# Four graph layers on eight cores: softmax shifts placed as 16-bit rows, layer norm roots on ScalarE, a shorter ELU, no count

### What is the reference?

```python
x = layernorm(x + L0(x, adj)); x = layernorm(x + L1(x, adj))     # attention from dot products, 4 heads
x = layernorm(x + L2(x, adj)); x = layernorm(x + L3(x, adj))     # attention from sums, 1 head and 4 heads

def L2(h, adj, W, a):                                            # L3: per head, W[h] is 128 x 32, mask is adj alone
    Wh = h @ W
    e = leaky_relu((Wh @ a1)[:, :, None] + (Wh @ a2)[:, None, :], 0.2)
    e = where((adj > 0) | eye, e, -inf)                          # L3: -9e15, so a row without neighbours takes the mean
    return elu(softmax(e, -1) @ Wh)

def layernorm(x): return (x - mean(x)) / sqrt(var(x) + 1e-5)
```

### What was edited?

- **Row term.** The query's own term leaves the row: the maximum is taken without it where possible, and the shift becomes max(0.2 x best, 0.8 x query + best). VectorE writes it in a high and a low bf16 part into `parts`. TensorE (4 matmuls with the 16-bit identity) and ScalarE (one copy of 33 rows) place it in all four heads, in place of SyncE's DMA in heads 1 to 3; `sel` is bf16 with 33 rows. `query_rows`, `rows_high`, `row_low` and `heads_rows_low` are gone, with their waits.
- **Count.** The 16 matmuls that counted each query's neighbours, and VectorE's comparison after them, are gone; rows without neighbours are found from the maximum. The fall-back is a sum of the values over all nodes (4 matmuls in place of 16) that GpSimd multiplies by the flag.
- **Roots.** ScalarE takes the root as a logarithm and an exponential, in place of GpSimd's addition and power, except in layer 1's first half.
- **ELU.** exp, then max(h, 0) + x, then + min(exp, 1), less the constant 1 that the norm removes: one operation of ScalarE fewer. Layer 2's first half has its exponential before the last step's.
- **Transposes.** The transpose of the first half into layer 3 stands behind layer 2's last weighing. In layer 3 a finished half is turned back two steps later than before.

```diff
--- before.py
+++ after.py
@@ -60,17 +60,22 @@
...
+PLACE_NEXT = {11: (1, 0), 15: (1, 1), 23: (2, 0), 30: (2, 1), 39: (3, 0), 46: (3, 1)}
 MAX_FIRST = {0: 4, 1: 5, 2: 6, 3: 7}
...
-ROWS_AT, VALUES_AT, QUERIES_AT, PLACE_AT = 0, 1, 2, 6
+VALUES_AT, QUERIES_AT, PLACE_AT = 1, 2, 6
 FALLBACK_AT = 9
-ROW_SHIFT, ROW_HIGH, ROW_LOW = 0, 32, 64
+ELU3 = 15
+ROOTS1 = (3, 6)
+LOW = 32
+PLACED = LOW + 1
 W3 = D + 1
...
@@ -321,6 +326,9 @@
...
+        def place_bank(layer, n, c):
+            return bank_of(layer, c, "place") if n == 0 else 5 - c
...
@@ -365,8 +373,8 @@
...
                 sp.wait_ge(s_ev["hrow"], ev("hrow", 3, c))
-                for kind in range(3):
-                    sp.dma_start(row_d[kind, :, cut(c)], rowp[:, kind, cut(c)].bitcast(F32)).then_inc(s_stored[kind], 16)
+                for kind in range(2):
+                    sp.dma_start(row_d[kind, :, cut(c)], rowp[:, kind, cut(c)]).then_inc(s_stored[kind], 16)
...
@@ -375,31 +383,13 @@
...
                 need(sp, s_score[3], TILES * (n - 1))
-                for kind in range(1, 4):
-                    sp.wait_ge(s_stored[kind], 16 * 2)
+                sp.wait_ge(s_stored[1], 16 * 2)
                 sp.dma_start(si8[3][n], row_d[1, n:n + 1, :].to_broadcast([P, NODES])).then_inc(s_si8[n], 16)
-                for k, at in enumerate((ROW_HIGH, ROW_LOW)):
-                    sp.dma_start(rows_of[3][n][at:at + 1, :].bitcast(F32), row_d[2 + k, n:n + 1, :]).then_inc(s_rows[n], 16)
-            def place_shift(n, c):
-                sp.wait_ge(s_shift[3], 2 * n + c + 1)
-                for it in blocks(c):
-                    sp.dma_start(rows_of[3][n][ROW_SHIFT:ROW_SHIFT + 1, it * P:(it + 1) * P].bitcast(F32),
-                                 nshift[:, n % 2, it:it + 1]).then_inc(s_place[n][c], 16)
-            sp.wait_ge(s_half[2], 2)
-            sp.wait_ge(s_zero, 1)
             load_keys(1)
-            for c in range(2):
-                sp.wait_ge(s_ev["hrow2"], ev("hrow2", 3, c))
-                sp.dma_start(row_d[3, :, cut(c)], rowp[:, 3, cut(c)].bitcast(F32)).then_inc(s_stored[3], 16)
             load_rows(1)
...
             for n in range(1, H):
-                for c in range(2):
-                    place_shift(n, c)
                 if n + 1 < H:
...
@@ -424,12 +414,13 @@
...
             pool.memset(expo[:, :], -0.5).then_inc(s_setup, 1)
-            pool.memset(rowst[:, :].bitcast(F32), 0.0).then_inc(s_sel, 1)
-            pool.memset(sel[:, :].bitcast(F32), 0.0).then_inc(s_sel, 1)
-            for k, (at, sign) in enumerate(((ROW_SHIFT, -1.0), (ROW_HIGH, 1.0), (ROW_LOW, 1.0))):
-                pool.wait_ge(s_sel, 2 + k)
-                pool.memset(sel[at:at + 1, :].bitcast(F32), sign).then_inc(s_sel, 1)
+            pool.memset(rowst[:, :, :], 0.0).then_inc(s_sel, 1)
+            pool.memset(parts[:, :, :, :], 0.0).then_inc(s_sel, 1)
+            pool.memset(sel[:, :], 0.0).then_inc(s_sel, 1)
+            for k, at in enumerate((0, LOW)):
+                pool.wait_ge(s_sel, 3 + k)
+                pool.memset(sel[at:at + 1, :], -1.0).then_inc(s_sel, 1)
             pool.wait_ge(s_sel, 5)
...
@@ -483,19 +472,16 @@
...
             power(2, "", 0)
-            power(2, "", 1)
-            pool.wait_ge(s_s1, UNITS1)
-            pool.memset(qs[:, 3, :].bitcast(F32), 0.0).then_inc(s_zero, 1)
+            pool.wait_ge(s_vtot, 1)
             for c in range(2):
-                power(3, "", c)
-            pool.wait_ge(s_spare, 2)
+                pool.wait_ge(s_alone, c + 1)
+                for it in blocks(c):
+                    pool.tensor_scalar(spare[:, it, :], vtot[:, :], alone[:, it:it + 1], None, ALU.mult).then_inc(s_spare, 1)
+            pool.wait_ge(s_spare, BLOCKS)
             for c in range(2):
...
                 pool.tensor_tensor(part, part, by_half(spare, c)[:, :, 0:F - D], ALU.add).then_inc(s_fallen, 1)
-            for c in range(2):
-                power(4, "", c)
...
@@ -514,14 +500,6 @@
...
-            def rows_high(stage, c):
-                act.wait_ge(s_ev["row_ps"], ev("row_ps", stage, c))
-                act.wait_ge(s_sel, 5)
-                for at in (ROW_HIGH, ROW_LOW):
-                    ins = act.activation(rowst[at:at + 1, cut(c)], ps[at:at + 1, bank_of(stage, c, "row"), :], ACT.Copy, scale=SLOPE)
-                ins.then_inc(s_ev["row"], 1)
             def spread_queries(stage, c):
...
@@ -534,15 +512,14 @@
...
                 act.wait_ge(s_ev["hrow_ps"], ev("hrow_ps", 3, c))
-                act.activation(rowp[:, 0, cut(c)].bitcast(F32), r, ACT.Copy)
-                act.activation(rowp[:, 1, cut(c)].bitcast(F32), r, ACT.Copy, scale=1.0 - SLOPE)
-                act.activation(rowp[:, 2, cut(c)], r, ACT.Copy, scale=SLOPE).then_inc(s_ev["hrow"], 1)
-            def place_shift(layer, c):
-                act.wait_ge(s_place_ps[layer], c + 1)
-                act.activation(rowst[ROW_SHIFT:ROW_SHIFT + 1, cut(c)],
-                               ps[ROW_SHIFT:ROW_SHIFT + 1, bank_of(layer, c, "place"), :], ACT.Copy).then_inc(s_placed[layer], 1)
+                act.activation(rowp[:, 0, cut(c)], r, ACT.Copy)
+                act.activation(rowp[:, 1, cut(c)], r, ACT.Copy, scale=1.0 - SLOPE).then_inc(s_ev["hrow"], 1)
+            def place_shift(layer, n, c):
+                act.wait_ge(s_place_ps[layer], 2 * n + c + 1)
+                act.activation(rowst[:, n % 2, cut(c)], ps[0:PLACED, place_bank(layer, n, c), :], ACT.Copy
+                               ).then_inc(s_placed[layer], 1)
...
@@ -553,21 +530,29 @@
...
-            def keep_spare(c):
-                act.wait_ge(s_spare_ps, c + 1)
-                act.activation(by_half(spare, c), ps[:, 5 - c, :].rearrange("p (t f) -> p t f", f=F), ACT.Copy,
-                               scale=1.0 / NODES).then_inc(s_spare, 1)
+            def keep_vtot():
+                act.wait_ge(s_vtot_ps, 1)
+                act.activation(vtot[:, :], ps[:, 5, 0:F], ACT.Copy, scale=1.0 / NODES).then_inc(s_vtot, 1)
...
                     act.wait_ge(s_fallen, c + 1)
-                act.activation(by_half(neg, c), by_half(cs, c), ACT.Exp).then_inc(s_ev["ex"], 1)
-                act.wait_ge(s_ev["ex"], ev("ex", stage, c))
-                act.activation(by_half(neg, c), by_half(neg, c), ACT.Relu, scale=-1.0, bias=unit[:, 0:1]
-                               ).then_inc(s_ev["e"], 1)
+                act.activation(by_half(neg, c), by_half(cs, c), ACT.Exp).then_inc(s_ev["e"], 1)
+            logs_taken = [0]
+            def root(stage, name, c):
+                k = 0 if name else 1
+                r = rstd[:, k, c * IB:(c + 1) * IB]
+                act.wait_ge(s_ev["var" + name], ev("var" + name, stage, c))
+                act.activation(r, mv[:, k, c * IB:(c + 1) * IB, 1], ACT.Ln, bias=eps[:, 0:1]).then_inc(s_logs, 1)
+                logs_taken[0] += 1
+                act.wait_ge(s_logs, logs_taken[0])
+                act.activation(r, r, ACT.Exp, scale=-0.5).then_inc(s_ev["rstd" + name], 1)
...
@@ -609,8 +594,13 @@
...
+            act.wait_ge(s_eps, 1)
             for e in range(8):
                 head_high(1, e)
+                if e == ROOTS1[0]:
+                    root(1, "0", 1)
+                if e == ROOTS1[1]:
+                    root(1, "", 1)
             turned(1, 1)
...
@@ -647,7 +637,7 @@
...
-            rows_high(2, 0)
+            root(2, "", 1)
             keep_values(2, 0)
...
@@ -683,30 +673,32 @@
...
                         relu(s)
-                place_shift(layer, 0)
+                place_shift(layer, 0, 0)
                 act.wait_ge(s_open[layer], bent(layer, RING - 1))
                 for s in range(total):
+                    if layer == 2 and s == ELU3:
+                        below_zero(3, 0)
                     exps(s)
...
                         relu(r)
-                    if s == ROWS_AT:
-                        rows_high(layer, 1)
                     if s == VALUES_AT:
...
                     if s == PLACE_AT:
-                        place_shift(layer, 1)
-                    if layer == 3 and s - 1 - FALLBACK_AT in (0, 1):
-                        keep_spare(s - 1 - FALLBACK_AT)
+                        place_shift(layer, 0, 1)
+                    if layer == 3 and s - 1 in PLACE_NEXT:
+                        place_shift(layer, *PLACE_NEXT[s - 1])
+                    if layer == 3 and s == FALLBACK_AT + 1:
+                        keep_vtot()
             heads(2)
-            below_zero(3, 0)
+            root(3, "", 0)
             turned(3, 0)
...
             spread_queries(3, 0)
-            rows_high(3, 0)
+            root(3, "", 1)
             keep_values(3, 0)
...
@@ -714,6 +706,7 @@
...
                 below_zero(4, c)
+                root(4, "", c)
...
@@ -757,13 +750,6 @@
...
-            def query_rows(stage, c):
-                for at in (ROW_HIGH, ROW_LOW):
-                    mm = pe.matmul(ps[at:at + 1, bank_of(stage, c, "row"), :], aa[:, stage - 2, 0:1], xT[:, cut(c)],
```

(162 more changed lines are left out.)

### Where does the old version spend its time?

The page is one execution under the profiler, slowest core; times in us unless marked ns, Lnnn a source line. Parts: engine busy times, 40 slices in busy tenths (PEclk is TensorE's granted clock), DMA queues, the critical chain, the costliest instruction groups (busy, mean ns, idle before and its releaser), DMA issues.

```text
span 389.7 us, 6127 instructions; the slowest of 8 cores (381.6 to 389.7 us)
## 1 busy us (share of the span) xinstructions
PE 311.0 (80%) x2162; PEld 155.8 (40%) x2162; DVE 291.8 (75%) x653; ACT 231.7 (59%) x367; POOL 115.2 (30%) x105
## 2 busy tenths in 40 slices
PE   1187899897883779999989766996978799989960
PEld 0023122222231156777867542794432333333320
DVE  0099989999779569999897656345797978786566
ACT  1043489786752448888676215761468759786640
POOL 8311012322545999999500200001100000001103
PEclk9999699998997799999999957998999989999995
DMA  6997000000002900000000000000013030100001
GB/s 121 190 182 116 1 0 3 0 2 1 3 0 28 188 2 3 2 1 3 0 2 3 3 0 0 2 3 0 5 62 110 1 110 2 55 0 3 0 0 54
DMA packets 11065, 12.23 MB, mean 31 GB/s; under 512 B 4438, under 2 KB 6870, under 8 KB 11036
## 3 DMA queue, kind: packets, MB, share of 16 engines
q0 software_dynamic: 3456, 6.29, 10.3%
q1 hardware_dynamic: 7580, 5.56, 5.4%
HBM read 17.47 MB, written 0.66 MB: 47 GB/s over the span
## 4 chain that ended last, share of the span: by engine, by line
PE 48%; DVE 30%; issue 9%; ACT 6%; DMA 4%; POOL 1%; SPq 0%; POOLq 0%; DVEq 0%; ACTq 0%
PE ps L913 6%; PE ps L1055 5%; DMA arena<-in_brow 4%; DVE vf L1249 4%; PE ps L903 4%; DVE arena L1325 4%; PE ps L923 4%; PE ps L999 3%; PE ps L1024 3%; DVE ks L1191 3%; PE ps L799 3%; PE ps L821 3%; PE ps L830 2%; DVE arena L1409 2%; PE ps L1066 2%
## 5 line engine op out<-in xcount | busy, mean ns | idle before, releaser
L678 ACT ACTIVATE arena<-mask_n,cols 128x512 f32<-128x512 f32 x38 | 27.2, 721 | 27.7 <-DVE mask_n L1495 27.6
L799 PE MATMUL ps<-xT,wts 128*32 128x512 f32 x224 | 35.5, 669 | 7.8 <-DVE ks L1191 3.1
L1409 DVE CUSTOM_DVE_ANT_0 arena<-ps,mask_n 128x1024 f32<-128x1024 f32 x32 | 39.0, 1218 | 3.5 <-PE ps L903 3.3
L647 ACT ACTIVATE arena<-arena,shmx 128x1024 f32<-128x1024 f32 x32 | 36.8, 1149 | 6.1 <-DVE shmx L1409 5.3
L1325 DVE SCALAR_TENSOR_TENSOR arena<-ps,mask_t 128x1024 f32<-128x1024 f32 x32 | 38.2, 1216 | 0.1
L585 ACT ACTIVATE arena<-arena 128x1024 f32<-128x1024 f32 x32 | 32.2, 1046 | 7.6 <-DVE arena L1325 7.6
L454 POOL TENSOR_SCALAR rstd<-mv 128x4 f32<-128x4 f32 x10 | 3.1, 308 | 111.9 <-DVE mv L1273 111.9
L913 PE MATMUL ps<-ident,arena 128*128 128x128 f32 x256 | 33.7, 274 | 0.3 <-ACT arena L624 0.3
L1055 PE MATMUL ps<-arena,v 128*33 128x512 f32 x128 | 33.9, 613 | 0.0
L465 POOL TENSOR_TENSOR cT<-cT,arena 128x512 f32<-128x512 f32 x14 | 17.9, 1278 | 53.4 <-DVE arena L1339 53.4
L913 PEld LDWEIGHTS ps<-ident,arena 128*128 128x128 f32 x256 | 29.3, 140 | 5.8 <-issue 2.1
(11 more groups left out here) (152 smaller groups left out, 638.6 us busy)
## 6 DMA issues: line engine op xcount, KB each, us to landing
mask_t<-in_adj_t POOLq DMA_DIRECT2D x16, 256.0 KB, 10.0
adj_n<-in_adj_n POOLq DMA_DIRECT2D x8, 256.0 KB, 20.9
qs<-row_d SPq DMA_DIRECT2D x3, 512.0 KB, 4.6
ks<-row_d SPq DMA_DIRECT2D x3, 512.0 KB, 3.8
x<-in_x SPq DMA_DIRECT2D x2, 256.0 KB, 8.8
out<-x SPq DMA_DIRECT2D x2, 256.0 KB, 2.3
wts<-in_wts SPq DMA_DIRECT2D x1, 448.0 KB, 20.8
arena<-in_brow SPq DMA_DIRECT2D x1, 256.0 KB, 16.9
```

What stands on the lines that cost most here:

```text
L647: act.activation(prob1[:, n % RING1, :], prob1[:, n % RING1, :], ACT.Exp, scale=-1.0, bias=shmx[:, n % 4:n % 4 + 1], accum_out=den[:, n:n ...
L678: act.activation(prob[:, r, :], src, ACT.Exp, bias=bias).then_inc(s_exp[layer], 1)
L799: mm = pe.matmul(ps[D * r:D * r + D, head_bank(stage, e), :], wts[:, weights(stage, name), D * h:D * h + D], xT[:, cut(c)], start=True, st ...
L1409: dve.tensor_tensor_reduce(prob1[:, n % RING1, :], pf[:, 2 * (n % 2) * HALF:(2 * (n % 2) + 2) * HALF], mask_n[:, i, :], 1.0, -LEAST, ALU.a ...
```

### What were the times without the change?

| | |
|---|---|
| times of three runs | 390.0, 390.9, 400.55 us; median 390.9 us |
| profiled execution, its own time | 391.51 us |
| its span, slowest core (all cores) | 389.7 us (381.6 to 389.7 us) |
| PE busy | 311.0 us, 80% |
| DVE busy | 291.8 us, 75% |
| ACT busy | 231.7 us, 59% |
| POOL busy | 115.2 us, 30% |
| chain that ended last | PE 48%, DVE 30%, issue 9%, ACT 6%, DMA 4%, POOL 1% |

### Faster or slower?

Slower: a run takes 2.4% more time than it did.

The kernel became slower: 406.91 us (median of four runs, 398.67 to 424.38) against 391.42 us. The ratio, 1.0238 (1.0125 to 1.0352), is taken without the runs in the chip's slower state (411.96 and 424.38 us of the changed kernel, 400.55 us of the kernel before), so it sets 398.67 and 401.86 us against 390.0 to 391.94 us. That it is slower is shown; whether by more than 2% is open. In the profiled execution (401.86 us, its span 400.1 us) the cores spread from 383.5 to 400.1 us, before from 381.6 to 389.7 us.

What follows compares the result with a forecast made beforehand. No one engine was taken to bound the stretch: layer 3's steps nearly TensorE-bound, joints chains between engines. Terms summed to 16.5 us off, less 2.5 us given back: 390.9 - 14 = 376.9, say 377 us, between 369 and 384 us.

Steps and rivals of the forecast that it cites:

- The 16-bit row term streams as many columns as before, so it gives little.: Row term's matmul: little gain expected, taken back by six more placements on TensorE and ScalarE; no separate size.
- The joint between layers 2 and 3: 7 us.: Layer 2 to 3: count, comparison, second ELU operation, GpSimd's power and the last weighing's wait go; 7 us off together.
- the 4 us that it and the comparison were put at: Joint from layer 2 to 3: TensorE's 3.63 us count and VectorE's 1.22 us comparison, about 4 us ahead of second transposes.
- gave back 2.5 us: Deducted from the gains: TensorE's clock may fall to 0.50 before layer 3, and busy VectorE absorbs some freed waits.
- Layer 2's beginning 1 us: Start of layer 2: changes to rows and power give 1 us.
- its steps 2.5 us: Layer 2's steps: TensorE's 2.9 us wait for the row's low part is gone; 2.5 us taken.
- Layer 3's first steps, without the low parts: 1 us.: First steps of layer 3: no low parts any more, 1 us off.
- TensorE's wait for VectorE's copies before a finished half is turned back: 4 us.: Layer 3: TensorE waited 5.8 us for copies, which now have two more steps; 4 us taken.
- a rival: Heads 1 to 3: six placements stalling TensorE 2 us each, clock staying low, end near 393 us; no separate chance given.
- The end: 1 us.: End of the kernel: the changed root and ELU give 1 us.

### Why was the prediction wrong: a 33-row matmul, not the gains that were listed?

A time of 377 us was forecast, a gain of 14 us, with slower by over 2% at one chance in fifty. The kernel took 406.91 us; the ratio, from its runs of 398.67 and 401.86 us, is 1.0238 (1.0125 to 1.0352).

**The main cause is the row term's matmul over 33 rows** (`sel` and `rowst` cut from 128 partitions to 33). With nothing but these two tensors at 128 partitions again, the extra rows zero, the changed kernel took 382.96 us (ratio to before 0.9797, interval 0.9716 to 0.9878): 17 us less than those two runs, and all four of its runs lie at 382.39 to 383.28 us. The 33 rows cost in two ways.

1. *The loads are exposed.* Mask and row term alternate, each with its own weights. With 128 or 65 rows the next weights (0.1 us) load while the matmul before runs, and matmuls start 0.22 us apart; with 33 rows each load begins with its own matmul and they start 0.32 us apart. Two steps of layer 3 take 2.26 us in place of 1.96, and there are 80 steps. From the first row term of layer 2 to the end, the seven cores without a long fall of the clock took 156 to 161 us with 33 rows, and all eight 148 to 150 us with 128. The Trainium skill, page "TensorE: Matmul & The Clock Gate", section "Step-by-step: what each phase is for", says that TensorE pulls a weight load ahead of running matmuls if the row groups don't conflict or the load goes to the background buffer, and that a load's length doesn't hang on the rows. The traces agree on the length (0.09 to 0.10 us at 33, 65 and 128 rows) and show loads pulled ahead at 65 and 128 rows and none at 33; what makes the difference between 33 and 65 no run shows.
2. *The clock falls and stays down.* With 33 rows TensorE's granted clock stayed at 0.50 (1.2 GHz) for 37.5 us inside layer 3 on one core of the profiled execution, and for 31 to 37.5 us on five of eight cores in another run with 33 rows. In the 10 us windows wholly inside these falls TensorE was busy 9.53 to 10.00 us. On the slowest core that head took 38.6 us in place of 22.9, and the slowest core sets the time. In four executions of the changed kernel with 65 or 128 rows (32 cores) the falls that began inside layer 3's steps lasted 3.4 us, and on three cores 6.8 us. Each of the six long falls began within 1.6 us of the end of a wait of 1.36 to 1.40 us for VectorE's shifts. With 65 or 128 rows the same waits were longer (up to 1.84 us) and the falls behind them 3.4 us, so what keeps the clock down is the 33 rows and not the waits. The fall ahead of and into layer 2's first steps was longer too: 13.7 to 23.9 us by core with 33 rows, 10.2 to 13.7 with 128. The level is real and not a fault of the record: the 33-row matmul took 0.60 us there against 0.39 elsewhere. The wait and the first steps of the fall on the slowest core:

```profile
342.25 0.39 PE L1009 MATMUL ps<-rowst,sel 33*128 33x512 bf16 x1
344.03 0.34 PE L776 MATMUL ps<-ident_b,parts 128*33 128x128 bf16 x3 [1.39 <-DVE parts L1223]
...
345.90 0.60 PE L1009 MATMUL ps<-rowst,sel 33*128 33x512 bf16 x1
```

The same page of the Trainium skill, section "What's actually happening", says that the default is the throttled clock and that activity releases it; here a TensorE that the profile shows busy 9.53 to 10.00 of 10 us wasn't released for over 30 us. Whether the few rows themselves or the gaps of the exposed loads keep it down isn't settled: no run had one without the other.

**The steps of the prediction, one by one.**

- *"The 16-bit row term streams as many columns as before, so it gives little."* This is the step that failed. It counted columns and left out the rows and the weight load between two matmuls. The row term, with six more placements, was expected to be neutral. Its 33 rows cost 9 us on the median core (158.1 against 149.2 us with 128 rows, from the first row term of layer 2 to the end), and 16 us more on the slowest through the clock.
- *The joint between layers 2 and 3: 7 us.* Too large. The operations did leave the chain (root 1.35 us on GpSimd, 0.54 on ScalarE; count and comparison gone), but the stretch from layer 2's last weighing to layer 3's first row term took 20.4 us against 19.8. The count had been what kept TensorE busy there: without it TensorE stood idle 3.54 us before the second transposes, the clock went to 0.50 for 6.8 to 17.1 us by core where it had been 3.4, and the next two spreading matmuls (rows that are copied to all partitions) took 2.07 us where they had taken 1.12. Nor was the count worth the 4 us that it and the comparison were put at. Before, on core 0, the norm that the second transposes need ended at 278.55 us and they started at 280.14, so the count of 3.63 us held them for 1.6 us:

```profile
277.43 1.12 DVE L1290 TENSOR_SCALAR x<-w,mv,rstd 128x128 f32<-128x128 f32 x4 [0.21 <-POOL rstd L457]
...
280.14 0.60 PE L728 MATMUL ps<-ident,x 128*128 128x128 f32 x4
...
281.69 1.12 PE L757 MATMUL ps<-xT,aaw 128*128 128x512 f32 x2 [0.95 <-DVE arena L1573]
```

With the 16 counting matmuls put back for nothing, the stretch took 18.1 us. The prediction named this mechanism and gave back 2.5 us for it and for VectorE together; the clock alone took 2.3 us, so that size was about right. But even with the count back only about 2 us of the 7 were there, and an unseparated part inside layer 2, whose last weighing no longer waits.
- *Layer 2's beginning 1 us, its steps 2.5 us.* Right in kind, too small: 2.0 us, and 3.3 us with the exposed loads on top; with 128 rows the steps gained 7.4 us (33.8 to 26.4). TensorE's waits for the low part of the row (2.9 us) and for the first transposes (3.1 us) are gone from them; the forecast had put the second into the joint.
- *Layer 3's first steps, without the low parts: 1 us.* Too small: head 0 took 22.7 us in place of 25.3, and 21.7 with 128 rows. How much of it the low parts gave isn't separated.
- *TensorE's wait for VectorE's copies before a finished half is turned back: 4 us.* The wait fell from 5.8 us to 0.8 or less, but TensorE met a new one a few steps off, for VectorE's shifts at the placements: 4.1 us in heads 1 to 3, and 5.2 us once the steps were fast. These placements are new in TensorE's stream. With 128 rows heads 1 and 2 took 21.7 and 22.5 us against 20.2 and 19.9 before. With 128 rows, the counting matmuls back and the placements 2 to 5 steps later, these waits were gone on the core that was looked at, and heads 1 to 3 took 2.9 us less than without the last of these edits. The prediction had set this down as a rival only with 2 us for each of six placements; three of them waited, 1.4 to 1.8 us each.
- *The end: 1 us.* Nothing came: 14.6 us from the last weighing in both. The root saves 0.5 us, but the second half's exponential now stands behind the first half's root in ScalarE's order, and VectorE waits 0.47 us for it (core 0, changed kernel):

```profile
375.96 0.30 ACT L552 ACTIVATE rstd<-mv,eps 128x4 f32<-128x4 f32 x1 [5.95 <-DVE mv L1233]
376.29 0.20 ACT L555 ACTIVATE rstd<-rstd 128x4 f32<-128x4 f32 x1
376.40 0.61 ACT L543 ACTIVATE xT<-cT 128x512 f32<-128x512 f32 x1
377.12 0.69 DVE L1247 SCALAR_TENSOR_TENSOR w<-xT,w 128x512 f32<-128x512 f32 x1 [0.47 <-ACT xT L543]
```

Of the forecast 14 us the other parts gave 8 to 9: with 128 rows alone the kernel took 382.96 us against 391.72 us for the kernel before in the same session. That this lies inside the forecast range of 369 to 384 us is partly luck, as the joint gave nothing and layer 2's steps 7.4 us in place of 2.5. With the counting matmuls back and later placements besides, two edits that the forecast didn't have, it took 378.56 us. One shape, passed over in a sentence, outweighed all of it.

### What carries over to other kernels?

When a change alters the shape of a matmul in a TensorE-bound loop, cost its weight load and its rows as well as its columns: look in the timeline whether each load begins under the matmul before it, or with its own. A tensor that needs only 33 partitions may be better off padded with zeros to 65 or 128, as it was here. And before taking work off an engine whose clock depends on being busy, ask what that work had kept warm: here 3.6 us of useless matmuls shortened their stretch by 2.3 us in the traces, a gain that the kernel's time is too coarse to show.

### What did the runs show of the hardware that was not expected?

- Alternating matmuls of 128 x 512 16-bit columns started 0.22 us apart when the second had 65 or 128 rows and 0.32 us apart when it had 33, though the loads took 0.09 to 0.10 us in all three.
- At 33 rows TensorE stayed at 1.2 GHz for up to 37.5 us inside layer 3's steps while busy 9.53 to 10.00 of 10 us; in the same steps at 65 and 128 rows it was back after 3.4 us, at most 6.8. Falls that began ahead of these steps, in the joint, where TensorE also waits, lasted up to 17.1 us at 33 and 65 rows and 13.7 at 128. In 32 bits, going from 128 to 65 rows alone made one such fall 6.8 us in place of 3.4 on all eight cores, and the time rose by 0.5% (ratio 1.0048, 1.001 to 1.0086).
